# GpSimd's fills between gathers: one of 640 elements for each block instead of one of 128 after each gather

## The diff under test

In passes 0 to 2 the fill after each gather is moved out of the loop over the tiles of a block: one fill follows the block's three gathers. Its tile grows from 128 to 640 bf16 elements a partition. The count that the semaphore wait compares with goes by blocks accordingly. Pass 3 is not touched.

```diff
--- before.py
+++ after.py
@@ -163,7 +163,7 @@
 EARLY = 3
 LAPS = 7
 BURST, REST = 2, 1024
-EARLY_REST = 128
+EARLY_REST = 640
 DIRECT = 2
 SPREAD = [(2, 4), (4, 8), (8, 13)]
 assert SPREAD[0][0] == DIRECT and SPREAD[-1][1] == NCH
@@ -780,9 +780,9 @@
                             out=(gath if l > 0 else gath_parts)[:, BT * place + j, :], out_offset=None, in_=table[l],
                             in_offset=bass.IndirectOffsetOnAxis(ap=src_sb[:, t:t + 1].bitcast(U32), axis=0),
                         ).then_inc(gathered[place], 16)
-                        if l < 3:
-                            after(pool, early_rested, BT * (BLOCKS_BEFORE[l] + n) + j)
-                            nc.gpsimd.memset(early_rest[:, :], 0.0).then_inc(early_rested, 1)
+                    if l < 3:
+                        after(pool, early_rested, BLOCKS_BEFORE[l] + n)
+                        nc.gpsimd.memset(early_rest[:, :], 0.0).then_inc(early_rested, 1)
                 if l < 2:
                     left_edges(l)
 
```

## The program it belongs to

```python
def _sage_conv(x, src, dst, W_l, b_l, W_r):
    msg_sum = jax.ops.segment_sum(x[src], dst, num_segments=N)
    deg = jax.ops.segment_sum(jnp.ones((src.shape[0],), x.dtype), dst, num_segments=N)
    agg = msg_sum / jnp.maximum(deg, 1.0)[:, None]
    return agg @ W_l.T + b_l + x @ W_r.T
...
h1 = jax.nn.relu(_sage_conv(x, src, dst, W_l1, b_l1, W_r1))
h2 = jax.nn.relu(_sage_conv(h1, src, dst, W_l2, b_l2, W_r2))
h2 = h2 + h1
out = _sage_conv(h2, src, dst, W_l3, b_l3, W_r3)
...
msg_in = jnp.concatenate([nodes[src], edge_features], axis=1)
messages = jax.nn.silu(msg_in @ mw1 + mb1)
aggregated = jax.ops.segment_sum(messages, dst, num_segments=nodes.shape[0])
upd_in = jnp.concatenate([nodes, aggregated], axis=1)
updated = jax.nn.silu(upd_in @ uw1 + ub1) @ uw2 + ub2
...
h = jnp.maximum(_layernorm(x, axis=-1), 0.0)
x = x + _L0_gnn_ref(h, edge_index, ...)
h = jnp.maximum(_layernorm(x, axis=-1), 0.0)
x = x + _L1_gnn_ref(h, edge_index, edge_attr_128, ...)
```

## The kernel as it stood

| what | us |
|---|---|
| time before, median of 3 runs | 2591.6 (2590.91 to 2603.92) |
| the profiled execution, its own time | 2600.08 |
| its span in the profile | 2598.3 |
| busy: PE (matmul) | 2033.2 (78%) |
| busy: POOL (GpSimd) | 2019.6 (78%) |
| busy: ACT, DVE | 1109.1 (43%), 1080.6 (42%) |

### Profiler output for the unedited kernel

One profiled execution on the slowest core, in us unless ns is written; L12 is line 12 of the kernel. 1 busy time (PEld: TensorE's weight loads), 2 busy tenths in 40 slices (PEclk: granted clock), 3 DMA queues, 4 the chain that ended last, 5 costly groups with the idle time before them and its releaser, 6 DMA issues.

```text
span 2598.3 us, 39439 instructions
## 1 busy us (share of the span) xinstructions
PE 2033.2 (78%) x10734; PEld 1534.6 (59%) x10734; DVE 1080.6 (42%) x3131; ACT 1109.1 (43%) x2015; POOL 2019.6 (78%) x2688
## 2 busy tenths in 40 slices
PE   1599988988898888999997777777776777777776
PEld 0244444444487776777775566666666666666665
DVE  8877767766433324544444122222222222222222
ACT  4776666665676665867674211111111111111111
POOL 4588888886688885888881778777787777777776
PEclk9689999999899999999998755555555555555555
DMA  4388888876687775777784333333333333333331
GB/s 119 129 298 301 272 280 265 290 259 227 215 259 245 240 230 169 226 231 247 241 255 128 95 96 101 92 99 100 100 96 100 96 96 100 101 95 96 101 96 44
DMA packets 262390, 443.71 MB, mean 171 GB/s; under 512 B 34708, under 2 KB 211031, under 8 KB 255511
## 3 DMA queue, kind: packets, MB, share of 16 engines
q1 hardware_dynamic: 196744, 259.07, 32.8%
q0 software_dynamic: 58224, 119.35, 16.2%
q10 hardware_dynamic: 7200, 62.72, 6.1%
HBM read 360.58 MB, written 80.42 MB: 170 GB/s over the span
## 4 chain that ended last, share of the span: by engine, by line
POOL 50%; PE 19%; issue 17%; DVE 7%; DMA 2%; ACT 2%; DVEq 1%; POOLq 0%; ACTq 0%
POOL gath L779 42%; PE bank L1063 7%; POOL rest L773 5%; POOL early_rest L785 4%; PE bank L1071 3%; PE bank L1013 2%; PE bank L1032 2%; DMA gath<-table,src_sb 2%; DVE region L1522 1%; PE bank L1093 1%; PE bank L1108 0%; PE bank L1245 0%; PE bank L1135 0%; ACT shared L905 0%; DVE acc L1721 0%
## 5 line engine op out<-in xcount | busy, mean ns | idle before, releaser
L779 POOL DMA_INDIRECT gath<-table,src_sb x1644 | 1602.6, 975 | 430.3 <-issue 401.6
L1013 PE MATMUL bank<-onehot,msg 128*128 128x31 f32 x1662 | 396.0, 392 | 336.0 <-DVE onehot L1467 210.8
L1013 PEld LDWEIGHTS bank<-onehot,msg 128*128 128x128 f32 x1662 | 362.7, 315 | 418.0 <-ACT msg L951 414.4
L951 ACT ACTIVATE msg<-msg 128x384 f32<-128x384 f32 x277 | 144.8, 523 | 997.4 <-DVE msg L1561 997.4
L1063 PE MATMUL bank<-unit,halves 128*128 128x500 f32 x1960 | 515.3, 410 | 17.9 <-ACT unit L520 12.1
L520 ACT CAST unit<-region 128x500 fp32r<-128x500 f16 x840 | 455.5, 607 | 126.5 <-PE bank L1063 122.5
L1561 DVE TENSOR_TENSOR msg<-bank,gath 128x384 f32<-128x384 f32 x277 | 154.5, 558 | 814.4 <-issue 414.3
L868 ACT CAST shared<-bank 128x490 f32 x600 | 373.7, 623 | 176.5 <-PE bank L1035 143.1
L1093 PE MATMUL bank<-mw,region 128*128 128x128 f32 x1662 | 427.8, 427 | 0.9 <-DVE shared L1608 0.9
L1063 PEld LDWEIGHTS bank<-unit,halves 128*128 128x128 f32 x1960 | 366.0, 196 | 95.0 <-ACT unit L520 22.2
L1093 PEld LDWEIGHTS bank<-mw,region 128*128 128x128 f32 x1662 | 371.7, 320 | 12.5 <-issue 12.5
(11 more groups left out here) (150 smaller groups left out, 1428.7 us busy)
## 6 DMA issues: line engine op xcount, KB each, us to landing
region<-counts SPq DMA_DIRECT2D x196, 875.0 KB
counts<-shared ACTq DMA_DIRECT2D x50, 1225.0 KB
region<-in_edge_T SPq DMA_DIRECT2D x138, 384.0 KB, 3.2
gath<-table,src_sb POOLq DMA_INDIRECT x1644
table<-shared SPq DMA_DIRECT2D x36, 256.0 KB, 2.3
table<-parts SPq DMA_DIRECT2D x12, 384.0 KB, 2.6
acc<-in_x SPq DMA_DIRECT2D x12, 256.0 KB, 5.1
shared<-in_x SPq DMA_DIRECT2D x12, 256.0 KB, 7.6
```

The source lines that it names most:

```text
L779: pool.indirect_dma_start(out=(gath if l > 0 else gath_parts)[:, BT * place + j, :], out_offset=None, in_=table[l], in_offset=bass.Indirec ...
L1013: mm = nc.tensor.matmul(summed_in(l, n)[:, 0:W], of, onehot[:, n % HOTS, j, :], start=(j == 0), stop=(j == BT - 1))
```

## Timing with the edit

The kernel now needs 2.2% more time.

| | us |
|---|---|
| before, median of 10 runs | 2596.2 (2588.96 to 2605.6) |
| after, median of 10 runs | 2654.7 (2645.11 to 2661.64) |
| ratio | 1.0225, 95% interval 1.0203 to 1.0247 |
| the profiled execution: its own time, its span | 2664.0, 2662.2 |

A forecast was written before the change was run, and what follows sets the result against it. GpSimd's back-to-back gathers were taken to bound passes 0 and 1; blocks 0.25 us longer cost 30, 19 and 2 us in passes 0 to 2, about 51 on 2591.6, less 2: 2641 us, range 2618 to 2656.

The forecast's parts named there:

- GpSimd is the chain in passes 0 and 1: Passes 0 and 1: GpSimd's gathers run back to back, it hardly waits, and its last gathers gate each pass's end.
- Leaving out a fill gives back 0.09 us: GpSimd, passes 0 to 2: gathers without a fill between stand 0.30 us apart instead of 0.17 + 0.22.
- The fill's cost goes by elements: The long fill in passes 0 to 2: 640 elements a partition take 0.64 us, by elements and not bytes.
- The rival that the prediction named: Fill runs by bytes, about 0.37 us; block 3.99 us, rows ready earlier, time 2575 us; faster was given 0.06.
- Pass 1, forecast at 19 us: Pass 1: 77 blocks, each 0.25 us longer, cost 19 us on the path.
- Pass 0, forecast at 30 us less 2 us: Pass 0: 117 blocks, each 0.25 us longer, cost 30 us; 2 us off for gathers that other traffic stretches.
- The 2 us taken off for stretched gathers: Pass 0: other traffic stretches gathers now, 1.07 us against 0.95, so 2 us were taken off the loss.
- Pass 2, forecast at 2 us: Pass 2: GpSimd delayed 19 us, but last gathers are used 22 us after last issue, so 2 us counted.
- The sum: Whole kernel: about 51 us of loss on 2591.6, with 2 us taken off, giving 2641 us.
- Its block before: GpSimd's block of three gathers before the change: 3 x (0.95 + 0.22 + 0.17), put at 4.0 us.

## Looking back

### Why the prediction was right, and where its sizes were off

The main cause of the measured outcome, 2596.2 to 2654.7 us: passes 0 and 1 last as long as GpSimd takes to issue their gathers, and the change made GpSimd's block of three gathers longer, 4.26 us instead of 4.0 us. With the new place and a fill of 326 elements, whose block again takes 4.0 us, the kernel took 2589.4 us against 2595.8. With the old place and 230 elements, whose block takes 4.27 us, it took 2647.2 us. So the place of the fill matters through the block's time, and by itself at most by the 6 to 8 us that these pairs differ.

- **GpSimd is the chain in passes 0 and 1.** The prediction said so because GpSimd's gathers ran back to back. This held, in pass 1 more plainly than in pass 0. Of the chain of waits in pass 1, GpSimd's gathers, its fills and issue were 88% before and 89% after. In pass 0 they were 60% before, with TensorE's matmuls most of the rest, and 85% after. Shortening GpSimd's block made the kernel faster too: 38 us with one fill of 128 elements a block, 54 us with none.
- **Leaving out a fill gives back 0.09 us, not its whole 0.22 us.** The prediction read from pass 3 that two neighbouring gathers stand 0.30 us apart, while a gather after a fill stands 0.17 us behind it. The timeline after shows just these two gaps, and GpSimd's idle time ahead of gathers rose by 76 us in passes 0 to 2 for it. A fill thus costs its length less about 0.13 us, once for each fill: against a block without fills (3.75 us), one fill of 0.22 us adds 0.09 us, one of 0.39 us adds 0.25 us, and one of 0.65 us adds 0.51 us. Three fills hide three times 0.13 us, one hides it once; that difference, 0.26 us, is what the block lost. Whoever had counted only the fills' busy time would have said no change: 185.1 us before, 181.7 us after.
- **The fill's cost goes by elements.** Estimated at 0.64 us for 640 bf16 elements from the durations of other fills; it took 0.65 us in passes 1 and 2. The rival that the prediction named, cost by bytes with rows ready earlier, and so 2575 us, fell with that: 326 elements took 0.39 us and 640 took 0.65 us, which is 0.83 ns an element, and 128x1024 f32 in pass 3 takes 0.97 us, the same slope at twice the bytes. Nor did bunching give back the time that the rival hoped for: bunched gathers at the old block time of 4.0 us took 2589.4 us, 6 us less than before.
- **Pass 1, forecast at 19 us,** lost 19.4 us.
- **Pass 0, forecast at 30 us less 2 us,** lost 37.2 us, and this is the term that was mis-sized. GpSimd's own time there, gathers, fills and the idle time ahead of the gathers, rose from 514.7 to 550.1 us, by 35.4 us. The idle time gave 32.8 us, where the forecast's gaps make 30. The fills took 1.6 us less in all than before, where its sizes make 2.3 us less; each ran longer in pass 0 than in pass 1, but before and after alike. The 2 us taken off for stretched gathers had the wrong sign in these profiles: the gathers took 4.2 us more. In all six kernels' profiles that sum runs from 365.3 to 378.1 us, and not in the order of the block times. The lowest is the kernel with 230 elements after each gather, the highest the changed one, and pass 0 of the former lost only 20.9 us. So up to 13 us of pass 0 hang on how long its gathers took, and one profile of each kernel doesn't show why. The two lines before, then the two after (count, busy us, mean ns, idle ahead):

```profile
L779 POOL DMA_INDIRECT gath<-table,src_sb x351 | 373.9, 1065 | 57.7 <-issue 57.0 <-PE bank L1020 0.7
L785 POOL MEMSET early_rest<- 128x128 bf16 x351 | 83.1, 237 | 0.1
...
L779 POOL DMA_INDIRECT gath<-table,src_sb x351 | 378.1, 1077 | 90.5 <-issue 89.2 <-PE bank L1020 1.3
L785 POOL MEMSET early_rest<- 128x640 bf16 x117 | 81.5, 697 | 0.0
```

- **Pass 2, forecast at 2 us,** lost 5.0 us. Before, the last rows were used 22 us after the last gather was issued; after, 9 us. So GpSimd's delay of 20 us (310.5 to 330.5 us from first to last gather) was mostly absorbed there, but not wholly: TensorE's waits for gathered rows rose from 2.8 to 5.5 us.
- **The sum,** 2641 us, was 14 us below the time. Of that, 5 us is the base (2591.6 in the three runs at hand, 2596.2 in ten); the other 9 us are loss that it missed, 58 us against 49. In the profiles, whose loss is 64 us, it missed 9 us in pass 0, 3 us in pass 2 and 2 us in pass 3, which it put at nothing. Its block before is rounded too: 3 x (0.95 + 0.22 + 0.17) is 4.02 us and would make the block 0.24 us longer and pass 0 28 us; the timelines' 4.00 and 4.26 us bear out its 30 us.

What remains open beside the gathers of pass 0 is why VectorE's slower operations there (told at the end) cost so little. They can't be the main cause: VectorE's key comparisons took 227.4 us in the kernel with 326 elements a block, more than the 211.9 us before, and it was not slower; they took 223.1 us in the kernel with 230 elements a gather, less than that, and it was 51 us slower.

### What to carry to other kernels

Where an engine's instructions of one kind run back to back and the next stage waits for the last of them, take its period from the timeline, start to start, gaps included, and multiply. A filler instruction between two others may cost far less than its duration when it fits in a gap that is there anyway (0.22 us of fill cost 0.09 us here), and one long filler in place of three short ones has one such gap to hide in and not three (0.65 us of fill cost 0.51 us). Idle time put down to "issue" isn't always free time. Between the gathers of a pass it belonged to the period, and its growth cost time; ahead of the first gather of pass 3 it was free, and 15 us of it took up most of pass 2's delay.

### What the runs showed of the hardware

GpSimd's gap after an indirect DMA depends on what follows: 0.30 us ahead of another gather, none ahead of a fill, and 0.17 us between the fill and the next gather. So about 0.13 us of a fill fits into the gap of two gathers.

A long fill also goes with slower work on VectorE. VectorE's key comparison (128x540, bf16 from f16) took at least 0.34 us, and its mean in pass 0 was 0.39 us without fills, 0.40 us before and 0.47 us after. In the kernel after, four of them in a row took 2.11 us around one fill; first the group in pass 0 before and after (count, busy us, mean ns), then VectorE's timeline after, GpSimd's, and VectorE's before:

```profile
L1522 DVE TENSOR_SCALAR region<-iota_h,key 128x540 bf16<-128x540 f16 x574 | 211.9, 404 | 37.1 <-PE bank L1035 35.0
...
L1522 DVE TENSOR_SCALAR region<-iota_h,key 128x540 bf16<-128x540 f16 x574 | 246.4, 465 | 37.3 <-PE bank L1035 35.1
...
359.43 2.11 DVE L1522 TENSOR_SCALAR region<-iota_h,key 128x540 bf16<-128x540 f16 x4
...
360.03 0.74 POOL L785 MEMSET early_rest<- 128x640 bf16 x1
...
223.08 1.32 DVE L1522 TENSOR_SCALAR region<-iota_h,key 128x540 bf16<-128x540 f16 x4
```

Before the change, four of them took 1.32 us, beside a fill of 0.26 us. The extra 0.79 us is about the length of the fill, as if one of the four had to stand still for it; the fill took 0.74 us instead of 0.65 us. The Trainium skill, "SBUF — State Buffer", section "Who interferes with whom", says that GpSimd and VectorE's `tensor_scalar` in a two-port mode lock one shared port pair for a whole instruction. These rows agree with it as far as they go: both engines lost time. That the comparison ran in such a mode, no run here shows. In pass 0 VectorE's comparisons took 34.5 us more in all, and no run here shows a loss from that.
